# A mixture-of-experts stage on one core: the first layer's three products placed between the second layer's two groups

**Trace summary.** One profiled execution on the slowest core, in us unless ns is written; L12 is line 12 of the kernel. 1 busy time (PEld: TensorE's weight loads), 2 busy tenths in 40 slices (PEclk: granted clock), 3 DMA queues, 4 the chain that ended last, 5 costly groups with the idle time before them and its releaser, 6 DMA issues.

```text
span 451.3 us, 15075 instructions
## 1 busy us (share of the span) xinstructions
PE 401.0 (89%) x4868; PEld 345.6 (77%) x4868; DVE 363.1 (80%) x1086; ACT 319.0 (71%) x809; POOL 263.6 (58%) x335
## 2 busy tenths in 40 slices
PE   0787899999999999999999999999789979999910
PEld 0464799999999999999999999999655646666600
DVE  4999987888879797979798888888888657777716
ACT  1776867686868677777777786868568858888810
POOL 4644812356657575747474747576557776666730
PEclk9999999999999999999999999999989999999975
DMA  8600478647474756556474756210133433233139
GB/s 223 244 0 3 162 273 320 207 151 213 166 251 143 249 166 207 186 186 205 167 237 153 239 189 187 111 54 31 28 99 103 134 105 111 82 81 89 38 127 327
DMA packets 40681, 70.48 MB, mean 156 GB/s; under 512 B 5274, under 2 KB 22815, under 8 KB 40644
## 3 DMA queue, kind: packets, MB, share of 16 engines
q1 hardware_dynamic: 34356, 55.07, 39.3%
q0 software_dynamic: 5568, 13.24, 8.1%
q10 hardware_dynamic: 720, 1.70, 1.0%
HBM read 60.29 MB, written 10.69 MB: 157 GB/s over the span
## 4 chain that ended last, share of the span: by engine, by line
PE 45%; DVE 22%; issue 14%; SPq 5%; ACT 4%; DMA 4%; POOL 3%; DVEq 1%; POOLq 0%; ACTq 0%
PE bank L627 5%; PE bank L622 5%; PE bank L623 5%; PE bank L624 5%; PE o_ps L657 5%; PE o_ps L656 5%; PE o_ps L658 5%; DVE p_lo L1042 4%; POOL expert_rows L548 3%; DVE mask L1035 2%; SPq L318 2%; DVE ss L1008 1%; PE bank L749 1%; ACT bank L871 1%; DVE row_pick L1161 1%
## 5 line engine op out<-in xcount | busy, mean ns | idle before, releaser
L1042 DVE TENSOR_TENSOR p_lo<-bank,p_hi 128x512 f16<-128x512 f32 x169 | 115.8, 686 | 31.5 <-ACT bank L871 30.4
L870 ACT ACTIVATE p_hi<-bank 128x512 f16<-128x512 f32 x169 | 101.1, 598 | 55.0 <-PE bank L627 53.8
L656 PE MATMUL o_ps<-f_aug,p_hi 128*128 128x129 f16 x676 | 123.6, 219 | 0.8 <-DVE p_lo L1042 0.8
L657 PE MATMUL o_ps<-f_aug,p_hi 128*128 128x128 f16 x676 | 123.6, 220 | 0.0
L658 PE MATMUL o_ps<-f_aug,p_lo 128*128 128x129 f16 x676 | 123.1, 218 | 0.0
L871 ACT ACTIVATE bank<-bank 128x512 f32<-128x512 f32 x169 | 100.8, 596 | 0.0
L622 PE MATMUL bank<-qk_hi 128*128 (+1 forms) x338 | 91.9, 272 | 2.7 <-DVE mask L1035 2.7
L627 PE MATMUL bank<-id,mask 128*128 128x128 f16 x676 | 92.9, 219 | 0.0
L624 PE MATMUL bank<-qk_hi,qk_lo 128*128 (+1 forms) x338 | 92.1, 272 | 0.0
L623 PE MATMUL bank<-qk_lo,qk_hi 128*128 (+1 forms) x338 | 92.0, 272 | 0.0
L548 POOL DMA_INDIRECT expert_rows<-adj_sb,y_idx x67 | 65.8, 983 | 25.6 <-issue 21.5
(11 more groups left out here) (175 smaller groups left out, 874.0 us busy)
## 6 DMA issues: line engine op xcount, KB each, us to landing
adj_sb<-in_adj_dram SPq DMA_DIRECT2D x24, 768.0 KB, 4.8
adj_sb<-in_adj_dram SPq DMA_DIRECT2D x12, 1024.0 KB
adj_sb<-in_adj_dram SPq DMA_DIRECT2D x12, 767.0 KB, 5.4
w_raw<-in_L_ffn_w_dram POOLq DMA_DIRECT2D x12, 512.0 KB, 6.0
adj_sb<-routed_rows SPq DMA_DIRECT2D x67, 65.0 KB, 1.9
out_dram<-x_sb SPq DMA_DIRECT2D x5, 320.0 KB, 4.2
qk_hi<-expert_rows SPq DMA_DIRECT2D x4, 320.0 KB, 7.2
qk_lo<-expert_rows ACTq DMA_DIRECT2D x4, 320.0 KB, 7.7
```

What stands on the lines that cost most here:

```text
L656: nc.tensor.matmul(o_ps[:, a, 0:D + 1], p_hi[:, b, at], f[:, 0:D + 1], start=first, stop=False)
L657: nc.tensor.matmul(o_ps[:, a, 0:D], p_hi[:, b, at], f[:, LO:LO + D], start=False, stop=False)
L870: nc.scalar.activation(p_hi[:, b, :], bank[b][:, :], ACT.Exp).then_inc(p_hi_done, 1)
L1042: nc.vector.tensor_tensor(p_lo[:, b, :], bank[b][:, :], p_hi[:, b, :], ALU.subtract).then_inc(p_lo_done, 1)
```

**Timings so far.**

| what | value |
| --- | --- |
| profiled execution | 452.97 us, span 451.3 us |
| busy share of the span | TensorE 89%, VectorE 80%, ScalarE 71%, GpSimd 58% |
| 405 to 415 us (late tiles) | TensorE busy 10.00 us, VectorE 7.52, ScalarE 8.66, GpSimd 7.03, granted clock 1.00 |
| one late tile | 1.40 us: the first product of the first layer starts at 404.81, 406.21 and 407.61 us |
| first-layer products | start 0.22 us apart (406.21, 406.43, 406.65) |
| second-layer products | start 0.05 to 0.06 us apart (405.80, 405.85, 405.91, ..., 406.08) |
| row transposes of one tile | first starts at 406.86 us, the hidden transposes at 406.97 us |
| ScalarE's one-column copies | 405.20 for 0.18 us, 405.28 for 0.19 us |
| GpSimd scatter of one tile | mean 977 ns, about 0.42 us idle before it, ended by "issue" |

**Task.**

```python
    logits = jnp.einsum('bsd,de->bse', x, gate_w) + gate_b
    top_probs, top_idx = jax.lax.top_k(softmax(logits), 2)
    ...
    h1 = jnp.einsum('bsd,edh->bseh', x, w1)           # 128 -> 256
    h2 = jnp.einsum('bsd,edh->bseh', x, w2)           # 128 -> 256
    hidden = jax.nn.silu(h1) * h2
    expert_out = jnp.einsum('bseh,eho->bseo', hidden, w3)   # 256 -> 128
    return jnp.einsum('bseo,bse->bso', expert_out, dispatch)
```

**Patch.** For the 40 late tiles the two functions for TensorE's turn are replaced by one. Its order is: hidden transposes of tile i-2; first product of the first layer of i; three products of the second layer of i-3; second product of i; row transposes of i+1; the other three products of the second layer of i-3; third product of i. The early tiles and all other engines are as they were.

```diff
+            def expert_late(i, k8, out_of, in_of):
+                if before(i, SLOTS + 2):
+                    b4, b2 = (k8 - 2) % 4, k8 % 2
+                    pe.wait_ge(hid_done, i - 1)
+                    for k in range(2):
+                        last = nc.tensor.transpose(bank[2 + b2][:, k * P:(k + 1) * P], hid_sb[:, b4, k * P:(k + 1) * P], id32[:, :])
+                    last.then_inc(ht_ps, 1)
+                def first_layer(n, x, w):
+                    if before(i, SLOTS):
+                        b4, b2 = k8 % 4, k8 % 2
+                        if n == 0:
+                            pe.wait_ge(xt_done, i + 1)
+                        done = nc.tensor.matmul(bank[b2][:, :], xt_sb[:, b4, x * P:(x + 1) * P], w[:, bass.ds(in_of, 1), :],
+                                                start=(n == 0), stop=(n == 2))
+                        if n == 2:
+                            done.then_inc(h_ps, 1)
+                def second_layer(k):
+                    b4 = (k8 - 3) % 4
+                    if k == 0:
+                        pe.wait_ge(ht_lo_done, i - 2)
...
+                    nc.tensor.matmul(y_bank[b4], hh, wh, start=(k == 0), stop=False)
+                    nc.tensor.matmul(y_bank[b4], hl, wh, start=False, stop=False)
+                    done = nc.tensor.matmul(y_bank[b4], hh, wl, start=False, stop=(k == 1))
+                    if k == 1:
+                        done.then_inc(y_ps, 1)
+                first_layer(0, 0, w12_hi)
+                second_layer(0)
+                first_layer(1, 1, w12_hi)
+                if before(i + 1, SLOTS):
+                    transpose_rows(i + 1, (k8 + 1) % 8)
+                second_layer(1)
+                first_layer(2, 0, w12_lo)
...
             for i in range(EARLY, SLOTS + 3):
-                expert_out(i, i % 8, expert_of[i - 3])
-                expert_in(i + 1, (i + 1) % 8, expert_of.get(i))
+                expert_late(i, i % 8, expert_of[i - 3], expert_of.get(i))
```

More of the change, by code:

```diff
@@ L776, in expert_out @@
                     last.then_inc(y_ps, 1)
+            def expert_late(i, k8, out_of, in_of):
[18 more added lines that the diff above has]
+                        pe.wait_ge(ht_lo_done, i - 2)
+                    hh, hl = ht_hi[:, b4, k * P:(k + 1) * P], ht_lo[:, b4, k * P:(k + 1) * P]
+                    wh = w3_hi[:, bass.ds(out_of, 1), k * D:(k + 1) * D]
+                    wl = w3_lo[:, bass.ds(out_of, 1), k * D:(k + 1) * D]
+                    nc.tensor.matmul(y_bank[b4], hh, wh, start=(k == 0), stop=False)
[10 more added lines that the diff above has]
+                first_layer(2, 0, w12_lo)
             expert_of = dict(enumerate(early))
```

**After the run.** The kernel now needs 1.5% more time.

The changed kernel takes 459.11 us (median of 4 runs, 459.01 to 460.27) against 453.34 us for the kernel before (4 runs): ratio 1.0147, 95% interval 1.0113 to 1.0182. It is slower by 1.5%; 457.6 us had been forecast. The profiled execution's span is 457.4 us, against 451.3 us.

The account below looks back on a forecast made before the run. The prediction took a ring through ScalarE, VectorE and TensorE as the bound: 3.02 us for two tiles, 1.51 each against 1.40. Forty late tiles at 0.11 us more cost 4.4 us, giving 457.6 us, between 452.5 and 462.

Parts of the forecast that it names:

- The ring: Late tiles: scaling, copies, silu, gate product, low part, row copy, first product, back to scaling; 3.02 us for two tiles.
- The total: Forty late tiles at 0.11 us more each cost 4.4 us, the rest of the kernel untouched: 457.6 us.
- TensorE sets the pace.: In the 40 late tiles before the change, TensorE is never idle and a turn takes 1.40 us.
- The 0.07 us gap: On TensorE before the change, between the last second-layer product at 406.08 and the first-layer product at 406.21.
- The strongest other side: VectorE's row copy comes in time, TensorE's gap closes, 40 tiles give back about 3 us: 450.4 us; no separate chance given.
- GpSimd's 1.40 us a tile: GpSimd takes 0.98 and 0.42 us of issue a tile; it would have to go faster for any gain.

**Why the prediction was right.**

The main cause: with the second layer's result finished just ahead of the first layer's, ScalarE's fixed order (scaled result, two copies, silu) makes silu late, VectorE's fixed order (gate product, low part, row copy) passes that on to the row copy of the tile two ahead, and TensorE's first product, now earlier in its turn, waits for that copy. The ring takes 3.04 us for two tiles, 1.52 each, where a turn took 1.40. The two interventions that show it leave TensorE's order as changed: with ScalarE's scaling moved behind silu and the high part, the kernel took 455.1 us instead of 459.1, and a turn 1.425 us; with two more small copies between scaling and silu it took 461.8 us, and a turn 1.614.

- *The ring and its size.* The prediction summed 0.45 + 0.42 + 0.34 + 0.34 + 0.39 + 1.08 = 3.02 us, 1.51 a tile. The trace after has, from the scaling at 405.07, silu at 405.51 (0.44), gate product 405.93 (0.42), low part 406.27 (0.34), row copy 406.60 (0.33), first product 407.02 (0.42), next scaling 408.11 (1.09): 3.04 us. The one term off by 0.03 is the way from the copy to TensorE: 0.14 us after the copy's end, an estimate of 0.10 had been made, although the rows of the kernel before already held 0.15 (406.06 to 406.21). Silu was to start 0.25 us after its input is ready; 0.23 was measured. One part was luck: the low part also needs ScalarE's high part of the same tile, which the prediction did not follow. It ended at 406.16 us, 0.11 us before the low part started; with silu taken ahead of the scaling, and the high part behind both, it did hold the low part, and the kernel took 458.5 us.
- *The shape.* The prediction spoke of 1.51 us for each tile. The turns are not equal: 1.37 and 1.67 us alternate, and TensorE waits in every second one. Only the mean was foreseen.
- *The total.* Forty tiles at 0.11 us gave 4.4 us. The late turns measured 4.68 us more over 38 turns, 4.9 by the same rate for 40, but the medians differ by 5.77 us (5.1 to 8.3 by the interval). The term that is missing is about 1 us outside those turns. In the one pair of profiles the changed kernel's last early silu, which comes ahead of all changed code, was already 1.92 us later (372.80 against 370.88), and the first late one 1.43 us later (374.88 against 373.45). Of the 1.92 us, 0.56 were there at 30 us, in attention (the same ScalarE instruction at 30.18 against 29.62 us). In the profiles of the six other variants that last early silu stood 0.1 to 1.2 us later than in the kernel before, although up to there all seven have the same instructions; so this lateness differs from one execution to the next, and four runs of the kernel before alone spread over 2.9 us (450.82 to 453.74). Whether a part of it belongs to the change stays open: no run was made for it.
- *"TensorE sets the pace."* True of the kernel before only in part. It showed no idle time, yet its turn was a ring too: row transposes, row copy 0.31 us later, first product 0.44 us later, next row transposes 0.65 us later, together 1.40 us. The 0.07 us gap that the prediction saw ahead of the first product was, by the trace, the wait for the copy, which ended at 406.06, 0.15 us before the product; with a wait that the profile does name, in the kernel after, it is 0.14 us. No run tested this ring in the kernel before.
- *The strongest other side.* That the copy might come in time and the gap close, for 450.4 us, did not happen; even with the scaling out of the ring the turn was 1.425 us, not below 1.40.
- *GpSimd's 1.40 us a tile.* The prediction counted its 0.42 us between scatters against any gain. It can go faster: in the kernel before two of its last scatters start 1.28 us apart (428.53, 429.81), with 0.30 us between them, and the last four of the kernel after follow at 1.28 to 1.29 us, so the 1.40 us of the steady turns was not its own pace.
- *Splitting the groups.* That it costs TensorE time of its own was the rival after the result. The turn without a wait takes 1.37 us, less than before, and with the groups still split the kernel took 455.1 us once the scaling was moved, and 456.1 us with the first product put behind three of the second layer's.

The Trainium skill, in "Perfetto Trace Analysis", section "Optimization Strategy", advises to find the gaps on the engine that should be busiest and the semaphore each waits on, and to let that dependency start sooner; it adds that a gap repeating over a stretch can mean too few buffers. The first part agrees with this case: the gap in every second turn, 0.31 us over the other turn's (0.56 less 0.25), led to the row copy. The second does not apply here: with the same buffers and another order on ScalarE the turn fell from 1.523 to 1.425 us.

**What to carry to other kernels.**

When engines with fixed orders feed one another, a turn can be no shorter than the longest ring through them divided by the tiles it spans, and turns of unequal length that alternate, as the 1.37 and 1.67 us here, point to a ring over two tiles; before moving an instruction on one engine, follow its result through the orders of the others back to that engine, and sum the starts. Putting a result just ahead of another that the same engine needs next delays the work on the second by everything queued between them (here 0.23 us for silu), and idle time elsewhere on that engine did not make up for it. An experiment that reorders one step must be summed over all rings: moving the row transposes behind three more short products made a new ring of 1.52 us that hid the old one.

**What the runs showed of the hardware that was not expected.**

Two one-column copies added between scaling and silu, whose like the trace shows as 0.18 us long each, lengthened the ring by 0.18 us together, 0.09 each: the next instruction starts before the one ahead of it has ended. The Trainium skill, "ScalarE: Activation LUTs", section "What ACT_TABLE_LOAD costs", says that back-to-back activations overlap by about 93 ns; the trace of the changed kernel agrees, for copies on the same engine, with 405.34 and 405.42 us as starts of two of 0.18 and 0.19 us, an overlap of 0.10 us.

A TensorE that the profile shows busy all the time can still be held by a wait of about 0.07 us in each turn: the shown length of a matmul (0.22 us for products that follow one another at 0.06) covers the gap. Here the kernel before showed 10.00 us busy of 10, while the starts show its first product held each turn by the row copy, 0.15 us after that copy's end.
